# Second attention: first rows placed tile to tile, first results loaded in halves, clears and combination moved

### What is the reference?

```
x = x + attn_a(layernorm(x))
x = x + ffn(layernorm(x))
x = x + attn_b(layernorm(x))
x = x + ffn(layernorm(x))

def attn_b(x):                      # 16 heads of width 8
    q, k, v = split(x @ W_qkv.T + b_qkv)
    scores = q @ k.T / sqrt(8) - slope[h] * |i - j|
    return (softmax(scores) @ v) @ W_out.T + b_out

def ffn(x):                         # 8 experts, the best 2 of each token
    xn = layernorm(x) * ln_g + ln_b
    abel = gelu(xn @ abel_w + abel_b)
    moe = sum over the 2 chosen experts: weight * (gelu(xn @ w1 + b1) @ w2 + b2)
    nonabel = moe @ rot
    g = sigmoid(concat(abel, nonabel) @ mix_w + mix_b)
    return x + abel * (1 - g) + nonabel * g
```

### What was edited?

Batch 0's query and key parts go from their tiles to `QB` and `KAb` directly, by transfers of 8 rows each: 48 for queries, 48 for keys, issued by SyncE except for 6 by ScalarE, and 8 for the fixed rows. The key parts are kept in slots 2 and 3 of `KM` for that time. The squares of batch 0 are made by ScalarE, and GpSimd adds the output bias behind the bound. The first products with `blkb` ("m") stand ahead of the keys. Batch 0's results are loaded and combined in halves in both feed-forward phases. The clears of the second attention run ahead of the combination of batch 0; the combination of batches 1, 2 and 3 is spread over other steps; the mirrors of later slots and the statistics of batch 1 stand in other steps. In the first attention a step's routing statistics, normalisations and vector reads of routing stand behind the other vector reads of that step.

```diff
@@ attn_a_vector
+                for job in a_jobs(T):
+                    if job in A_VREAD and job[0] not in ("kv",) + ROUTE_KINDS_A:
+                        a_vector_read(e, job)
                 for g in a_route(T, "statistics"):
                     route_statistics(e, g)
                     route_variances(e, g)
...
                 for job in a_jobs(T):
-                    if job in A_VREAD and job[0] != "kv":
+                    if job in A_VREAD and job[0] in ROUTE_KINDS_A:
                         a_vector_read(e, job)
@@ Ffn.sync
                 for i in range(BATCH):
-                    e.dma_start(O[:, i * TPB:(i + 1) * TPB, :, :].rearrange("p t k c -> p t (k c)"),
-                                placed[2 * i * SEQ:2 * (i + 1) * SEQ, :].rearrange("(t p k) c -> p t (k c)", p=P, k=2)).then_inc(self.oload[i].sem, 16)
+                    for part, (first, last) in enumerate(result_parts(i)):
+                        e.dma_start(O[:, first:last, :, :].rearrange("p t k c -> p t (k c)"),
+                                    placed[2 * P * first:2 * P * last, :].rearrange("(t p k) c -> p t (k c)", p=P, k=2)).then_inc(self.oload[gates_before(i) + part].sem, 16)
@@ Ffn.combine
-                self.sum_experts(e, i)
-                self.subtract_branches(e, i)
+                parts = len(result_parts(i))
                 for half in range(2):
+                    if half < parts:
+                        self.sum_experts(e, i, half)
+                        self.subtract_branches(e, i, half)
                     self.add_gated(e, i, half)
@@ build
-        COMBINE = {(0, 4): ("sum", 2), (0, 5): ("subtract", 2), (1, 3): ("add0", 2), (1, 4): ("add1", 2),
-                   (1, 5): ("sum", 3), (1, 6): ("subtract", 3), (2, 2): ("add0", 3), (2, 4): ("add1", 3)}
-        GATES = {(0, 7): 2, (2, 0): 3}
+        COMBINE = {(0, 0): ("subtract", 1), (0, 1): ("add0", 1), (0, 2): ("add1", 1), (0, 7): ("sum", 2), (1, 3): ("subtract", 2),
+                   (1, 4): ("add0", 2), (1, 5): ("add1", 2), (1, 6): ("sum", 3), (2, 0): ("subtract", 3), (2, 1): ("add0", 3), (2, 2): ("add1", 3)}
+        GATES = {(1, 1): 2, (2, 0): 3}
+        FIRST_MIRRORS = {(0, 3): 1, (1, 7): 2, (2, 3): 3}
+        MIRRORS = {(0, 5): 1, (0, 6): 2, (0, 7): 3}
-        FIRST = [("xt", 0, 0), ("xt", 0, 1), ("q", 0, 0), ("q", 0, 1), ("k", 0, 0), ("k", 0, 1), ("m", 0, 0), ("m", 0, 1),
+        FIRST = [("xt", 0, 0), ("xt", 0, 1), ("q", 0, 0), ("q", 0, 1), ("m", 0, 0), ("m", 0, 1), ("k", 0, 0), ("k", 0, 1),
                  ("v", 0, 0), ("v", 0, 1), ("m", 0, 2), ("m", 0, 3), ("s", 0, 0)]
@@ attn_b_sync
+                if i == 0:
+                    place_q(e, 0)
+                    place_k(e, 0, 0, 2)
+                    for s in range(1, SLOTS):
+                        place_k(e, s, 0, R)
+                        place_q(e, s)
+                    continue
...
+        def place_q(e, s):
+            for r in range(R):
+                rows = slice(R * D * s + D * r, R * D * s + D * (r + 1))
+                for part, j in ((0, 0), (0, 1), (1, 2)):
+                    e.dma_start(QB[0][PART * r + D * j:PART * r + D * (j + 1), s, :].bitcast(F32), QS[rows, part, :].bitcast(F32)).then_inc(b_qld[s], 16)
+
+        def place_k(e, s, first, last):
+            e.wait_ge(b_ksplit, 1)
+            for r in range(first, last):
+                rows = slice(R * D * s + D * r, R * D * s + D * (r + 1))
+                for part, j in ((0, 0), (1, 1), (0, 2)):
+                    e.dma_start(KP[0][PART * r + D * j:PART * r + D * (j + 1), s, :].bitcast(F32), k_split(0)[rows, part, :].bitcast(F32)).then_inc(b_kld[s], 16)
@@ attn_b_gpsimd_norm
             e.wait_ge(b_xn, 2 * i + 2)
+            if i == 0:
+                e.wait_ge(b_bound, 1)
             xs = X[:, i * TPB:(i + 1) * TPB, :]
             e.tensor_tensor(xs, xs, obias[:, None, :].to_broadcast([P, TPB, P]), ALU.add).then_inc(b_xb, 1)
+            if i == 0:
+                return
@@ attn_b_scalar
-            e.wait_ge(b_ksplit, 1)
-            attn_b_k_rows(e, 0)
+            for r in range(R):
+                fixed = slice(PART * r + 3 * D, PART * (r + 1))
+                for rows, spread in ((QB[0], spreadQ), (KP[0], spreadK)):
+                    e.dma_start(rows[fixed, :, :].bitcast(F32), spread[:, 3, :, :].rearrange("(s r) d n -> r d s n", r=R)[r]).then_inc(b_fixed, 16)
+            read(e, "q", 0, 1)
+            e.activation(SQ, QT[:, :], ACT.Square).then_inc(b_sq, 1)
+            read(e, "k", 0, 1)
+            e.wait_ge(b_job, JOB["m", 0, 1] + 1)
+            e.activation(SQ, k_natural(0), ACT.Square).then_inc(b_sq, 1)
+            place_k(e, 0, 2, R)
             ffns[0].open_gate(e, 1)
@@ attn_b_vector
             bounds(e, 0)
             read_job(e, FIRST[12])
+            ffns[0].sum_experts(e, 1)
+            mirror(e, 0, 0)
             maxima_vector(e, 0)
-            mirror(e, 0, 0)
-            ffns[0].combine(e, 1)
             diagonal(e, 0)
@@ mirror
+            if i == 0 and s == 2:
+                e.wait_ge(b_kld[3], loaded(0))
@@ vector block
             ffns[0].vector(e)
+            attn_b_clears(e)
             ffns[0].combine(e, 0)
@@ build
+        def result_parts(i):
+            return [(i * TPB + GROUP * x, i * TPB + GROUP * (x + 1)) for x in range(2)] if i == 0 else [(i * TPB, (i + 1) * TPB)]
```

More of the change, by code:

```diff
@@ L598, in a_scalar_read @@
                 e.activation(b2r[:, :], b[0:EXPERTS, 0:P], ACT.Copy).then_inc(a_sread, 1)
+        ROUTE_KINDS_A = ("fx", "fa", "fc")
         def attn_a_vector(e):
@@ L1107, in __init__ @@
                 self.back = [signal(f"tile_stored{n}", 1, tiles) for n in range(DEPTH)]
-                self.oload = [mark(f"results_loaded{i}", 16) for i in range(BATCH)]
-                self.z, self.gate = mark("z_ready", BATCH), mark("gate_ready", BATCH)
+                self.oload = [mark(f"results_loaded{n}", 16) for n in range(gates_before(BATCH))]
+                self.z, self.gate = mark("z_ready", gates_before(BATCH)), mark("gate_ready", gates_before(BATCH))
                 self.added = mark("x_updated", 2 * BATCH)
@@ L1215, in open_gate @@
             def open_gate(self, e, i):
-                self.z.wait(e, i + 1)
-                ts = slice(i * TPB, (i + 1) * TPB)
-                e.activation(ZA[:, ts], ZA[:, ts], ACT.Tanh, bias=mixh[:, 0:1], scale=0.5).then_inc(self.gate.sem, 1)
+                for part, (first, last) in enumerate(result_parts(i)):
+                    self.z.wait(e, gates_before(i) + part + 1)
+                    e.activation(ZA[:, first:last], ZA[:, first:last], ACT.Tanh, bias=mixh[:, 0:1], scale=0.5).then_inc(self.gate.sem, 1)
             def jobs(self):
@@ L1339, in vector, with sum_experts @@
                 v_steps.end(NTILES // DEPTH - PIECES)
-            def sum_experts(self, e, i):
-                ts = slice(i * TPB, (i + 1) * TPB)
-                self.oload[i].wait(e, 16)
+            def sum_experts(self, e, i, part=0):
+                ts = slice(*result_parts(i)[part])
+                self.oload[gates_before(i) + part].wait(e, 16)
                 z = ZA[:, ts].unsqueeze(2)
@@ L1348, in sum_experts, with subtract_branches @@
                 v_steps.chain(e, e.tensor_tensor(O[:, ts, 0, 0:P], O[:, ts, 0, 0:P], O[:, ts, 1, 0:P], ALU.add))
-            def subtract_branches(self, e, i):
-                ts = slice(i * TPB, (i + 1) * TPB)
+            def subtract_branches(self, e, i, part=0):
+                ts = slice(*result_parts(i)[part])
                 v_steps.chain(e, e.tensor_tensor(O[:, ts, 0, 0:P], O[:, ts, 0, 0:P], AB[:, ts, :], ALU.subtract))
             def add_gated(self, e, i, half):
-                ts = slice(i * TPB, (i + 1) * TPB)
-                if half == 0:
-                    self.gate.wait(e, i + 1)
+                if half < len(result_parts(i)):
+                    ts = slice(*result_parts(i)[half])
+                    self.gate.wait(e, gates_before(i) + half + 1)
                     v_steps.chain(e, e.tensor_scalar(ZA[:, ts], ZA[:, ts], 0.5, 0.5, ALU.mult, ALU.add))
@@ L1490, in build @@
         b_kld = [sem(f"b_k_rows_loaded{s}") for s in range(SLOTS)]
+        b_fixed = sem("b_fixed_rows_loaded")
         b_kb = sem("b_k_mirrored")
@@ L1607, in k_split @@
         def k_split(i):
-            return QS[:, :, :] if i else EX[:, 4:6, :].bitcast(F32R)
+            return QS[:, :, :] if i else KM[:, 2:4, :]
         def attn_b_sync(e):
@@ L1614, in attn_b_sync @@
                 e.wait_ge(b_qsplit, i + 1)
-                for s in range(SLOTS if i else 0):
-                    e.wait_ge(b_qld[s], 16 * i)
+                if i == 0:
[5 more added lines that the diff above has]
+                    continue
+                for s in range(SLOTS):
+                    e.wait_ge(b_qld[s], loaded(i - 1))
                 for part, j in ((0, 0), (0, 1), (1, 2)):
@@ L1620, in attn_b_sync, with loaded @@
                     e.wait_ge(b_scores, UNITS * (i - 1))
```

(71 more changed lines are left out.)

### What did one profiled run look like?

One profiled execution on the slowest core, in us unless ns is written; L12 is line 12 of the kernel. 1 busy time (PEld: TensorE's weight loads), 2 busy tenths in 40 slices (PEclk: granted clock), 3 DMA queues, 4 the chain that ended last, 5 costly groups with the idle time before them and its releaser, 6 DMA issues. The chain is left out here.

```text
span 1382.6 us, 26252 instructions
## 1 busy us (share of the span) xinstructions
PE 1100.6 (80%) x8218; PEld 638.7 (46%) x8219; DVE 784.4 (57%) x2381; ACT 758.9 (55%) x1151; POOL 403.2 (29%) x389
## 2 busy tenths in 40 slices
PE   4898878862788982389999999999999873989880
PEld 3565545551677872123333233323333321778770
DVE  3767768766456545665435545554554634566445
ACT  2322221215355550179999789978999873544540
POOL 3222262755244442110001203220310422343541
PEclk9999988975899996689999999999999975999995
DMA  7010000116334334603300320033000115333326
GB/s 235 1 49 1 10 27 1 62 64 226 110 117 134 115 129 139 213 1 108 107 1 1 107 107 27 9 108 107 27 10 1 35 64 194 106 127 114 130 99 194
DMA packets 79177, 118.11 MB, mean 85 GB/s; under 512 B 14032, under 2 KB 53232, under 8 KB 78128
## 3 DMA queue, kind: packets, MB, share of 16 engines
q1 hardware_dynamic: 65424, 89.98, 19.0%
q0 software_dynamic: 9088, 20.00, 4.3%
q10 hardware_dynamic: 4576, 6.97, 1.8%
HBM read 59.54 MB, written 42.23 MB: 74 GB/s over the span
## 5 line engine op out<-in xcount | busy, mean ns | idle before, releaser
L1999 PE MATMUL pairC<-EX,V9b 128*9 128x512 f32 x2048 | 275.2, 610 | 4.5 <-DVEq L1928 2.0
L1183 POOL DMA_INDIRECT placed<-YG,DTI x156 | 152.1, 975 | 226.8 <-DVE YG L1312 196.1
L1688 ACT ACTIVATE EX<-pairA 128x1024 f32<-128x1024 f32 x171 | 178.9, 1046 | 21.4 <-DVE pairA L1887 14.0
L1688 ACT ACTIVATE EX<-pairJ 128x1024 f32<-128x1024 f32 x171 | 178.9, 1046 | 21.1 <-DVE pairJ L1887 15.1
L1688 ACT ACTIVATE EX<-pairB 128x1024 f32<-128x1024 f32 x170 | 177.8, 1046 | 22.2 <-DVE pairB L1887 18.8
L931 POOL DMA_INDIRECT routed<-XNR,DI x128 | 125.6, 982 | 193.7 <-DVE XNR L1067 158.8
L1414 PE MATMUL pairC<-w2r,HT 128*128 x1248 | 154.6, 277 | 3.7 <-issue 3.0
L1414 PEld LDWEIGHTS pairC<-w2r,HT 128*128 128x128 f32 x1248 | 149.4, 192 | 12.4 <-issue 9.8
L1208 ACT ACTIVATE XGT<-pairJ,lnbT,lngT 128x256 f32<-128x256 f32 x78 | 44.0, 564 | 143.1 <-PE pairJ L1397 143.1
L1249 ACT ACTIVATE HT<-pairA,WT 128x256 f32<-128x256 f32 x208 | 85.3, 471 | 60.7 <-PE pairA L1404 60.4
L1404 PE MATMUL pairA<-XGT,WT 128*128 128x256 f32 x416 | 102.7, 391 | 0.0
(11 more groups left out here) (362 smaller groups left out, 2061.4 us busy)
## 6 DMA issues: line engine op xcount, KB each, us to landing
WT<-W SPq DMA_DIRECT2D x78, 258.0 KB, 2.5
XG<-routed SPq DMA_DIRECT2D x78, 144.0 KB, 2.3
O<-placed SPq DMA_DIRECT2D x8, 1056.0 KB, 9.1
QB<-spreadQ SPq DMA_DIRECT2D x16, 512.0 KB, 5.2
spreadQ<-QS SPq DMA_DIRECT2D x12, 512.0 KB, 5.0
KAb<-spreadK SPq DMA_DIRECT2D x12, 512.0 KB, 4.9
spreadK<-QS SPq DMA_DIRECT2D x9, 512.0 KB, 5.0
W<-in_w_dram SPq DMA_DIRECT2D x2, 2048.0 KB, 8.5
```

The costliest lines, as they stand in the source:

```text
L1183: e.indirect_dma_start(out=placed, out_offset=bass.IndirectOffsetOnAxis(ap=DTI[:, k, a:a + 1], axis=0), in_=YG[:, k, a, :], in_offset=None ...
L1688: e.activation(EX[:, N % 6, :], pairs3[N % 3][:, :], ACT.Exp).then_inc(b_exp, 1)
L1999: last = e.matmul(bank[6 + U % 2][PART * r:PART * r + D + 1, :], VB[:, i % 2, g, R * s + r, :], EX[:, (2 * T + r // 2) % 6, 512 * (r % 2): ...
```

### How fast was the old version?

| | us |
|---|---|
| median of 3 runs | 1387.8 (1382.65 to 1390.11) |
| the profiled execution's own time | 1384.55 |
| its span | 1382.6 |
| PE busy | 1100.6 |
| VectorE (DVE) busy | 784.4 |
| ScalarE (ACT) busy | 758.9 |
| GpSimd (POOL) busy | 403.2 |
| from 540 to 580: PE busy, VectorE busy, ScalarE busy | 13.11, 27.11, 0.00 |
| from 640 to 1130: PE busy, VectorE busy, ScalarE busy | 463.38, 244.02, 435.40 |
| from 1350 to 1382: PE busy, VectorE busy | 0.00, 19.99 |

### Did it help?

Change in run time: -1.3%.

| | before | after |
|---|---|---|
| median, us | 1388.95 (1382.65 to 1391.03) | 1368.08 (1367.04 to 1372.16) |
| ratio after to before | | 0.9866, 95% interval 0.9842 to 0.9890 |
| the profiled execution's own time | 1384.55 | 1368.49 |
| its span | 1382.6 | 1366.6 |

The kernel became faster by 1.1 to 1.6%, 20.9 us between the medians (the median of before holds one run more than the one above). The profiled executions lie 16.0 us apart. The table cuts that difference at events that both traces have: each stage is the difference of two starts in the timelines (the last one runs to an end). A mask is VectorE's first score mask of a chunk in the first attention, counted from 0 to 31; the begin is the mark that VectorE sets when batch 0 is combined; a mirror is VectorE's signed copy of one slot's keys, for which the first scores wait.

The account below looks back on a forecast made before the run. Between the first feed-forward and the second attention's first exponential, a chain of small steps and transfers, not engine throughput, was the limit. 13 + 1.5 + 1 + 1, about 16.5 us off, gave 1371 us, range 1361 to 1382.

Parts of the forecast that it names:

- the reordered reads of the first attention give about 1 us: First attention: serving its vector reads in the new order was forecast to take about 1 us off.
- The first exponential starts near 572: 13 us earlier: Second attention's start: VectorE reaches the mirror at about 569, and the first exponential moves from 585.58 to near 572.
- The placement's issue: Start of second attention: 0.475 us per small issue with gap; slot 0's 18 on SyncE take about 8.5 us from 555.5.
- The clears (1.3 us) and the splits (3 us): Second attention's start: clears done in the earlier wait, about 1.3 us; both splits lose the GpSimd overlap, about 3 us.
- The overlap with GpSimd: Query split before second attention: 2.79 us where a same-sized pass takes 1.2, the difference laid to GpSimd's square.
- Halves give about 1.5 us here, and about as much in the last tail: Loads of first results after both feed-forward phases: halves instead of a whole transfer give about 1.5 us at each.
- Later pieces of combination merely change step; about 1 us: Second attention, later batches: combination pieces only move to other steps, for about 1 us off.
- The way to the other side: Second attention: at 0.95 us per placement, slot 2's mirror holds VectorE some 22 us; end near 1399 us. Slower: chance 0.07.

### Why was the prediction right in its total and wrong in its parts?

Forecast were 1371 us, with a range of 1361 to 1382, against 1387.8 before; measured were 1368.08. The direction, the place of the largest gain and the total were right: terms of 13 us for the second attention's start, 1.5 for the last tail, 1 for the first attention and 1 for the later pieces, 16.5 together, against 18.6 by the ratio (0.9866 of 1388.95 us). Two sizes were far off, on opposite sides, and the misses partly covered each other: that the total came so close is luck.

**The main cause of the gain is waiting taken away in two places.** The start of the second attention, from the first load of results to the first exponential, fell from 52.70 to 42.16 us in the traces, 10.5 us. The stretch of the first attention that has routing in it, from VectorE's score mask of chunk 13 to that of chunk 31, fell from 176.13 to 167.47 us, 8.7 us. With the first attention's old order put back alone the kernel took 1376.0 us, and with the reorder alone in the kernel before 1380.4 us where that took 1385.8: by the medians (the changed kernel took 1368.1) the reorder is worth 5.4 to 7.9 us, by the ratios 5.7 to 9.8. For the start the runs with a part put back are told below.

**The step that failed: "the reordered reads of the first attention give about 1 us".** It gave no account of who waits for the reads. Before, VectorE did 2.8 us of routing statistics and only then read the two results of the matrix exponential, although they were ready; TensorE's next jobs need those banks, and VectorE then waited 2.56 us for TensorE's scores. With the reads first, mask 13 to mask 14 took 8.27 us in place of 10.89, and two more such steps gained 2.6 and 2.5 us. A moved piece of 2.8 us was counted as work that stays, but it stood in a loop of two engines that wait for each other, so nearly its whole length came off at each place. TensorE's clock lengthened the wait before: behind 3.79 us without work its granted clock was 0.50 (1.2 GHz) until the scores were there. With the reads first such a step took 8.3 us at either clock.

**"The first exponential starts near 572: 13 us earlier" was too much by 2.5 us for the start.** The trace has 569.40, but 5.6 us of its lead had been won before the load of results. Two terms were mis-sized.
- The placement's issue was put at 0.475 us, taken from loads out of DRAM at the kernel's start. It measured 0.625 us on SyncE, 0.685 with the gap (8.21 us for 12). Slot 0's keys, split at 557.58, could be issued there from 560.31 only, and VectorE stood 2.17 us before its mirror.
- The clears (1.3 us) and the splits (3 us) came off, but most of it was spent again ahead of the keys. From the begin to the normalisation it was 6.38 us before and 5.03 after, and each split took 1.6 us less; yet from the begin to the end of the key split it was 21.80 before and 20.43 after. The two reads of the squared queries' products, 0.69 us each, now stand ahead of the keys, whose reads began 2.04 us after the end of the query split, where they had followed at once; and the second query product came 0.96 us after VectorE was ready for it, where it was 0.35 before.

**What was right there.** The overlap with GpSimd was the reason of the long splits: 2.79 us while GpSimd squared, 1.23 after. The Trainium skill, page "SBUF — State Buffer", section "SBUF: two separate sides", says that VectorE and GpSimd share one pair of ports as an exclusive lock: where a VectorE instruction has two inputs in SBUF and a GpSimd instruction reads SBUF, the later one stands still. The trace agrees at both places: before, the query split ended 1.07 us after GpSimd's square (560.49 and 559.42), and the moved bias addition of GpSimd (560.58 to 562.92) now stretches a small addition of VectorE from 0.17 to 1.25 us. The rows and the combination were the rest of the start. With the rows sent through DRAM again the first exponential came 5.55 us later, counted from the load of results, and the kernel took 1372.5 us. With batch 1's combination back before the first diagonal it came 3.42 us later and the kernel took 1377.0; of those 8.9 us 3.4 are this wait, 1.6 come some 40 us on at a lower granted clock of TensorE (0.91 where the changed kernel has 1.00), and almost 4 are not explained. No run puts the squares, the clears or the whole loads back alone; their shares are read from the stages of the traces.

**"Halves give about 1.5 us here, and about as much in the last tail".** The data came 1.6 us earlier at both places, but the first load to the begin gained 0.79 us and the tail 0.73. VectorE works without a gap from the first half on, and two halves cost it more than one whole: 2.99 and 2.98 us against 5.12 in the last phase (from the starts of the sums). Half of the earlier landing is paid back in fixed costs.

**"Later pieces of combination merely change step; about 1 us".** First to last exponential took 1.72 us less (538.60 against 540.32). That this is a gain is not shown: with the same pieces in the same steps it took 538.12 us in the kernel with the first attention's old order and 542.61 in the one with the rows through DRAM.

**The way to the other side**, in which each placement takes 0.95 us to issue and slot 3's keys hold the mirror of slot 2, did not come, and was near: that mirror waited 0.28 us for a key placement, at 606.49. With 0.685 us a placement the 78 issues up to slot 3's keys ended just before it was needed.

### What carries over to other kernels?

An engine's program order decides which waits it hands on: when it serves a chain of another engine and also has work of its own with slack, the reads that free the other engine's buffers go first; moving 2.8 us of statistics behind two reads was worth 2.6 us at each of two places and 2.5 at a third. When a bounce is replaced by many small transfers, the issuing queue can become the bottleneck (here the first keys waited until 560.31 behind 8.21 us of query placements): price it with issues of the same kind (tile to tile here), times all those ahead of the first rows needed. And a total that comes out right says little; compare stage by stage, and take unchanged stages of several traces as the measure of chance.

### What did the runs show of the hardware?

The issue of a transfer took the queue a time that depends on more than its size: 0.43 us on SyncE for 128 rows (64 KB) out of DRAM, 0.625 for 8 rows (32 KB) from tile to tile, and on ScalarE's queue 0.32 for 8 partitions of fixed rows (128 KB) out of DRAM against 0.72 for 8 rows from tile to tile. Why is not shown.

ScalarE's queue, the fixed rows of the changed kernel (ns):

```profile
L1712 ACTq DMA_DIRECT2D QB<-spreadQ x4: 323/323/574, 537.3 to 539.6; - x4
```

Stages of unchanged code differed by up to 5.1 us between traces (218.26 to 223.38 us in the last feed-forward), about half of what either main part of this change gives (8.7 and 10.5 in the traces).
